# Expert outputs written to rows of their own and merged by pairs, and the early dense blocks sent through the tile lists

**Profile.** How to read it: one execution, slowest core, us unless ns; L and a number is a source line. 1 busy time by engine, 2 the same in 40 slices (tenths; PEclk the granted TensorE clock), 3 DMA queues, 4 the chain that set the end, 5 groups by cost and what they waited for, 6 DMA issues and landing times.

```text
span 1568.0 us, 21109 instructions
## 1 busy us (share of the span) xinstructions
PE 1201.0 (77%) x6086; PEld 1008.9 (64%) x6087; DVE 798.4 (51%) x2598; ACT 424.9 (27%) x794; POOL 1024.7 (65%) x1040
## 2 busy tenths in 40 slices
PE   0366888888876887778887877797779587868788
PEld 0255777777765765666666766586658475756677
DVE  6744555566564554545544645464537353634334
ACT  5302222223222323233223322232313222311122
POOL 6556556565667777777777767776776666676740
PEclk9889999899997888889878978897989797979999
DMA  9655454545545555564556555565555565567653
GB/s 333 207 184 179 148 158 142 177 140 166 175 118 153 155 146 152 138 179 133 173 135 175 162 152 138 158 167 160 137 160 152 154 168 138 148 152 199 171 145 94
DMA packets 149747, 251.81 MB, mean 161 GB/s; under 512 B 25088, under 2 KB 86784, under 8 KB 149504
## 3 DMA queue, kind: packets, MB, share of 16 engines
q0 software_dynamic: 55536, 126.90, 31.8%
q1 hardware_dynamic: 90832, 120.25, 23.9%
q10 hardware_dynamic: 3264, 3.28, 0.6%
HBM read 212.09 MB, written 38.24 MB: 160 GB/s over the span
## 4 chain that ended last, share of the span: by engine, by line
PE 35%; another core or an unknown queue 22%; DVE 20%; issue 13%; POOL 5%; DMA 2%; ACT 2%; DVEq 2%; SPq 0%; POOLq 0%; ACTq 0%
PE bank L828 10%; PE bank L904 8%; PE bank L930 7%; DVE agg L1177 4%; POOL ring L584 3%; DVE onehot L1118 3%; DVE heap L1294 3%; PE bank L938 2%; PE bank L857 2%; PE bank L859 2%; PE bank L816 2%; ACT heap L689 1%; PE bank L954 1%; DMA heap<-in_x 1%
## 5 line engine op out<-in xcount | busy, mean ns | idle before, releaser
L584 POOL DMA_INDIRECT ring<-feature_table,src_sb x768 | 748.0, 974 | 389.3 <-issue 206.7
L828 PE MATMUL bank<-ring,onehot 128*128 128x257 f32 x1568 | 429.9, 414 | 99.0 <-issue 46.9
L828 PEld LDWEIGHTS bank<-ring,onehot 128*128 128x128 f32 x1568 | 321.7, 209 | 170.4 <-issue 121.1
L904 PE MATMUL bank<-row_t,heap 128*128 128x128 f32 x1520 | 224.9, 302 | 78.5 <-DVE heap L1294 39.6
L904 PEld LDWEIGHTS bank<-row_t,heap 128*128 128x128 f32 x1520 | 206.6, 214 | 93.9 <-issue 93.3
L1294 DVE TENSOR_TENSOR heap<-bank,b_sb 128x512 f32<-128x512 f32 x127 | 87.7, 690 | 327.0 <-remote 264.3
L930 PE MATMUL bank<-heap 128*128 x760 | 216.9, 427 | 32.8 <-issue 23.2
L751 ACT ACTIVATE heap<-heap 128x512 f32<-128x512 f32 x127 | 80.2, 632 | 482.8 <-DVE heap L1294 360.3
L930 PEld LDWEIGHTS bank<-heap 128*128 128x128 f32 x760 | 153.8, 212 | 70.1 <-issue 50.1
L1177 DVE SCALAR_TENSOR_TENSOR agg<-bank,in_first,agg 128x257 f32 x196 | 94.5, 482 | 142.9 <-remote 98.2
L744 ACT ACTIVATE row_t<-bank,gb_sb 128x128 f32<-128x128 f32 x190 | 76.5, 453 | 235.1 <-remote 191.4
(11 more groups left out here) (162 smaller groups left out, 1244.7 us busy)
## 6 DMA issues: line engine op xcount, KB each, us to landing
heap<-in_w SPq DMA_DIRECT2D x270, 256.0 KB
ring<-feature_table,src_sb POOLq DMA_INDIRECT x768
row<-expert_rows SPq DMA_DIRECT2D x95, 129.0 KB
xf<-in_x SPq DMA_DIRECT2D x49, 128.0 KB
ff<-feature_table SPq DMA_DIRECT2D x49, 128.0 KB
out<-xf SPq DMA_DIRECT2D x45, 128.0 KB
feature_table<-heap SPq DMA_DIRECT2D x6, 896.0 KB
heap<-in_w SPq DMA_DIRECT2D x4, 1024.0 KB
```

Of the source, the lines that this page charges most:

```text
L584: pool.indirect_dma_start(ring[:, q * GT + i, 0:D], None, x if t < RAW else table, bass.IndirectOffsetOnAxis(src_sb[:, k:k + 1], 0)).then_ ...
L828: last = pe.matmul(bank[t % 2][:, 0:D + 1], onehot[:, q, i, :], ring[:, q * GT + i, :], start=(i == 0), stop=(i == GT - 1))
L904: last = pe.matmul(hidden_b[:, c * P:(c + 1) * P], w1_of[w][:, k, c * P:(c + 1) * P], turned[:, k, :], start=(k == 0), stop=(k == DK - 1))
```

**Timings so far.**

- median of the runs: 1565.93 us
- profiled execution, its time: 1569.79 us
- its span in the trace: 1568.0 us
- granted TensorE clock, mean: 0.882
- TensorE (PE) busy: 1201.0 us, 77%
- GpSimd (POOL) busy: 1024.7 us, 65%
- VectorE (DVE) busy: 798.4 us, 51%
- ScalarE (ACT) busy: 424.9 us, 27%
- moved by DMA: 251.81 MB, mean 161 GB/s

**Computes.**

```python
# 100000 edges src -> dst; dst is sorted
h = layernorm(x)
agg = segment_sum(h[src], dst)                 # 6250 x 256
x1 = x + h @ W_self + (agg / max(degree, 1)) @ W_neigh + b
n = layernorm(x1) * gamma + beta
top_vals, top_idx = top_k(n @ Wr + br, 2)      # 2 of 8 experts per node
w = softmax(top_vals)
y = sum over the two chosen e of w_e * (gelu(n @ W1[e] + b1[e]) @ W2[e] + b2[e])   # hidden width 512
out = x1 + y
```

**Patch.**

1. `DENSE_BLOCKS` is empty: all blocks but the last are routed into lists. The first list comes after block 4, not 8. There are 103 tiles, not 95.
2. A tile's weighed rows no longer add into `out`. Row 2n or 2n + 1 of a new table `node_rows` belongs to the first or second expert of node n, and a plain scatter writes it. A scatter waits for those before the last one only.
3. x1 is not stored; it stays in the place of the block's sums. A merge loads the pair of rows of each node of a block, adds the two, adds x1, and stores the block. Merges of blocks whose tiles are surely done are planned into the loop, two steps apart, with both additions on VectorE. The rest follow after the last tile, the first addition on GpSimd and the second on VectorE, three beside each expert of the last dense block.
4. A list first gives each expert its full tiles but one, and then the ones held back. This takes more small chained operations per list (up to 20, not 12). A check at six of the lists makes sure that the planned merges come late enough; otherwise a slow second pass runs.
5. W1 of the last dense block is loaded from ScalarE's queue. Empty tiles read one of 16 spare places.

```diff
-DENSE_BLOCKS = (0, 3, 6, 9)
+DENSE_BLOCKS = ()
+MERGE_CLAIMS = ((28, 12), (32, 16), (36, 20), (40, 24), (42, 28), (46, 32))
+MERGE_BUFFERS = 10
+MERGE_BEHIND = 6
-FIRST_LIST = 8
+FIRST_LIST = 4
...
+    merges = []
+    at = 0
+    for n, upto in (*MERGE_CLAIMS, (NB - 2, NB - 2)):
+        c = [n for n, _ in lists].index(n)
+        at = max(at, tile_at["add"][lists[c][1] - 1] + 4)
+        for m in range(len(merges) and merges[-1][0] + 1, upto + 1):
+            if m not in DENSE_BLOCKS:
+                merges.append((m, c, at if c < len(lists) - 1 and at < NG else None))
+                at += 2
...
+            def load_pair(i):
+                n, c, at = merges[i]
+                k = merge_buffer[i]
+                if k >= 2:
+                    sp.wait_ge(summed, NG)
+                io, base = merge_io[k]
+                sp.wait_ge(io, base + 32 * merge_use[i])
+                tiles_put(hold, main, lists[c][1])
+                b = NB - 1 - n
+                sp.dma_start(merge_b[k], node_rows[2 * P * b:2 * P * (b + 1), :].rearrange("(p c) d -> p (c d)", c=2)).then_inc(io, 16)
...
+            def store_merged(i):
+                k = merge_buffer[i]
+                sp.wait_ge(merged, i + 1)
+                io, _ = merge_io[k]
+                sp.dma_start(nodes(out, NB - 1 - merges[i][0]), merge_b[k][:, 0:D]).then_inc(io, 16)
...
-            def add_rows(S, j):
-                hold(S.y_added, 16 * j)
+                    tiles_put(hold, S, max(j - 1, 0))
...
                 hold(S.y_set, j + 1)
-                pool.indirect_dma_start(out, bass.IndirectOffsetOnAxis(row[S.slot(j, XR)][:, D + 1:R].bitcast(I32), 0),
-                                        y_out[S.slot(j, XY)][:, :], None, compute_op=ALU.add).then_inc(S.y_added, 16)
+                pool.indirect_dma_start(node_rows, bass.IndirectOffsetOnAxis(row[S.slot(j, XR)][:, D + 1:R].bitcast(I32), 0),
+                                        y_out[S.slot(j, XY)][:, :], None).then_inc(S.y_put[S.slot(j, 2)], 16)
...
+            for i in range(STAGE_MERGES, len(merges)):
+                add_pair(i)
...
+                after(dve.tensor_scalar(given[:, :], fresh[:, :], -1.0, 0.0, ALU.add, ALU.max))
+                after(dve.tensor_tensor_scan(upto[:, 1:], ones[0:1, 0:NE], given[:, :], 0.0, ALU.mult, ALU.add))
...
+            def add_pair(i):
+                k = merge_buffer[i]
+                io, base = merge_io[k]
+                dve.wait_ge(io, base + 32 * merge_use[i] + 16)
+                dve.tensor_tensor(merge_b[k][:, 0:D], merge_b[k][:, 0:D], merge_b[k][:, D:2 * D], ALU.add).then_inc(halved, 1)
+
+            def add_x1(i):
+                m = merge_b[merge_buffer[i]][:, 0:D]
+                dve.wait_ge(halved, i + 1)
+                dve.tensor_tensor(m, m, x1_of(main, merges[i][0]), ALU.add).then_inc(merged, 1)
...
                 for e in dense_in(t - 1):
                     dense_sum(e)
+                    for i in merges_beside(e):
+                        add_x1(i)
...
+                for i in merges_in(t):
+                    add_pair(i)
+                    add_x1(i)
```

More of the change, by code:

```diff
@@ L112, in plan @@
     tile_at["add"] = [max(tile_at["add"][:j + 1]) for j in range(len(tight))]
-    return done_at, block_at, dense_at, lists, tile_at, list_of, order
+    merges = []
[7 more added lines that the diff above has]
+                at += 2
+    return done_at, block_at, dense_at, lists, tile_at, list_of, order, merges
 def build(nc, x, src, dst, w_self, w_neigh, b_gnn, gamma, beta, w_r, b_r, w1, b1, w2, b2, out):
@@ L129, in build @@
     assert first_of[-1] == NB and NG % GS == 0 and NJ_ALL <= P and DK == 2 and NE == 8
-    done_at, block_at, dense_at, lists, tile_at, list_of, order = plan(NB, NG, NE)
+    done_at, block_at, dense_at, lists, tile_at, list_of, order, merges = plan(NB, NG, NE)
     NJ = len(list_of)
@@ L133, in build @@
     UNITS = EARLY + NJ
+    merge_buffer = [i % 2 if at is not None else i % MERGE_BUFFERS for i, (n, c, at) in enumerate(merges)]
+    merge_use = [merge_buffer[:i].count(merge_buffer[i]) for i in range(len(merges))]
+    STAGE_MERGES = len([at for n, c, at in merges if at is not None])
     unit_of_tile = [order.index((True, j)) for j in range(NJ)]
@@ L250, in build @@
         upto = sb("upto", [1, NE + 1])
+        given = sb("given", [1, NE])
+        rest_upto = sb("rest_upto", [1, NE + 1])
         handed = sb("handed", [1, NE])
@@ L261, in build @@
         two_shares = sb("two_shares", [P, 2])
-        acc = [dst_i[:, a * D:(a + 1) * D].bitcast(F32) for a in range(2)]
-        dense_t = dst_i[:, 2 * D:2 * D + DK * P].bitcast(F32).rearrange("p (k t) -> p k t", k=DK)
+        dense_t = dst_i[:, 0:DK * P].bitcast(F32).rearrange("p (k t) -> p k t", k=DK)
         assert 2 * D + DK * P <= NT
+        pair = sb("pair", [P, 2 * D])
+        ring_flat = ring[:, :, :].rearrange("p a b -> p (a b)")
+        merge_b = [dst_i[:, DK * P:DK * P + 2 * D].bitcast(F32), pair[:, :]]
+        merge_b += [ring_flat[:, k * 2 * D:(k + 1) * 2 * D] for k in range(MERGE_BUFFERS - 2)]
+        snap = sb("snap", [1, len(MERGE_CLAIMS), NE])
+        late = sb("late", [1, len(MERGE_CLAIMS) + 1])
         row = [sb(f"row{s}", [P, R]) for s in range(XR)]
@@ L366, in build @@
             sem(n) for n in ("d_hidden", "d_biased", "d_gelu", "d_result", "d_sum", "d_share", "d_out"))
+        halved, merged = sem("halved"), sem("merged")
+        merge_io = [(s, 16) for s in x_in] + [(sem(f"merge_io{k}"), 0) for k in range(MERGE_BUFFERS - len(x_in))]
         LAST = NB - 1
@@ L385, in early_in, with merges_in, merges_beside, tiles_put @@
             return [u for u in range(EARLY) if dense_at[step][u] - ahead == t]
-        def stores_of(slot, n):
-            return len([m for m in range(n + 1) if m % XF == slot and m not in DENSE_BLOCKS])
+        def merges_in(t, ahead=0):
+            return [i for i in range(STAGE_MERGES) if merges[i][2] - ahead == t]
+        def merges_beside(e):
+            return range(STAGE_MERGES + 3 * e, min(STAGE_MERGES + 3 * (e + 1), len(merges)))
+        def tiles_put(hold, S, count):
+            if S.planned:
+                for k in range(2):
+                    hold(S.y_put[k], 16 * ((count + 1 - k) // 2))
+            else:
+                hold(S.y_put[0], 16 * count)
+        def x1_of(S, n):
+            return agg[:, NB - 1 - n, 0:D] if S.planned else agg[:, bass.ds(n, 1), 0:D].rearrange("p o d -> p (o d)")
         def dense_in(t):
@@ L452, in close_lists @@
                     ends = load_values(mybir.EngineType.SP, end_i[0:1, e0:e0 + 4], NE * CAP - P, **unchecked)
-                    for end in ends:
-                        sp.dma_start(rows_tab[bass.ds(end, P), :], empty_row[:, :]).then_inc(S.ends_out, 16)
+                    for e, end in enumerate(ends):
+                        sp.dma_start(rows_tab[bass.ds(end, P), :], empty_row[:, e % 2, :]).then_inc(S.ends_out, 16)
                 sp.wait_ge(S.ends_out, 16 * NE)
[L457 to L463, removed]
             def load_early_w1(u):
@@ L472, in load_rows @@
                 s = S.slot(j, XR)
-                hold(S.y_added, 16 * S.freed(j, XR))
-                at, = load_values(mybir.EngineType.SP, list_i[0:1, bass.ds(j, 1), 1], NE * CAP, **unchecked)
+                tiles_put(hold, S, S.freed(j, XR))
+                at, = load_values(mybir.EngineType.SP, list_i[0:1, bass.ds(j, 1), 1], NE * CAP + (EMPTY - 1) * P, **unchecked)
                 sp.dma_start(row[s][:, :], rows_tab[bass.ds(at, P), :]).then_inc(S.row_in[s], 16)
@@ L494, in _ @@
                     sp.dma_start(b2_sb[:, :, :], b2.broadcast_to([P, NE * D]).rearrange("p (e d) -> p e d", e=NE)).then_inc(b_in, 16)
-                for n in routed_in(t, "store"):
-                    store_x1(main, n, NB - 1 - n)
+                if 2 * HK + 2 <= t < 2 * HK + 2 + EMPTY:
+                    i = t - (2 * HK + 2)
+                    sp.dma_start(rows_tab[NE * CAP + i * P:NE * CAP + (i + 1) * P, :], empty_row[:, i % 2 * 2, :]).then_inc(trash_out, 16)
+                for i in merges_in(t, -1):
+                    store_merged(i)
+                for i in merges_in(t, 2):
+                    load_pair(i)
                 for n in blocks_in(t, "turn", 2):
@@ L511, in _ @@
                     if c > seen:
+                        if c == len(lists) - 1:
+                            sp.wait_ge(trash_out, 16 * (EMPTY + 1))
                         all_placed(main, lists[c][0])
@@ L517, in _ @@
                     load_rows(main, j)
-            for e in range(NE):
-                load_w1(e)
+            for i in range(STAGE_MERGES, len(merges) + MERGE_BEHIND):
+                if i < len(merges):
+                    load_pair(i)
+                if i >= STAGE_MERGES + MERGE_BEHIND:
+                    store_merged(i - MERGE_BEHIND)
             sp.wait_ge(d_sum, 2 * (EARLY + NE))
-            sp.dma_start(nodes(out, 0), xf[LAST % XF][:, :]).then_inc(d_out, 16)
```

(93 more changed lines are left out.)

94 lines of the change are left out of this document (49 added, 45 removed).

**Effect.** New time over old: 1.0137, so slower.

The changed kernel takes 1587.09 us (median of 10 runs, 1578.94 to 1599.54), the kernel before beside it 1566.76 us (10 runs, 1557.85 to 1578.16). The ratio is 1.0137 with a 95% interval of 1.0096 to 1.0178: 1.4% slower, where 4% faster was forecast. The profiled execution has a span of 1589.8 us.

What follows compares the result with a forecast made beforehand. The prediction took TensorE to pace the loop of 196 groups, with GpSimd close behind. From 1566 us it took 65 for TensorE's work and 10 for both engines lighter, added 15 for merges: 1506 us, range 1465 to 1548 us.

Steps and rivals of the forecast that it cites:

- Step 1: Loop, early stretch: 32 dense units' 138.1 us of matmuls go, TensorE gets 95 us less net, about 65 us off the end.
- the takeover by the gatherings: Early loop, TensorE 86% busy: gatherings on GpSimd soon become the limit, so only about 65 of 95 us come off.
- Step 2: Loop: 8 added tiles at 4.65 us of TensorE each, 37 us in all, counted inside the net 95 us.
- Step 3: Loop, GpSimd: plain scatters near 1.02 us replace adding ones at 1.65 us, about 50 us less; 10 us gained.
- Step 4: Final stretch: of some 48 merges about 30 fit the loop, some 17 follow the last tile; 15 us added.
- The rival that the prediction named: Whole kernel: engine latencies hold the loop, only 15 us off; end merges cost 35 us; 1586 us; slower by over 1%: 0.07.

**Why the prediction was wrong.**

**The main cause.** The prediction took TensorE for the engine that paces the loop, and so counted about two thirds of the matmul time that it took away as gained. But the 32 early dense units (a unit is one block of 128 nodes through one expert) ran nearly for free: with them alone taken out, the kernel before took 1537.2 us and not 1569.1 us, 32 us less for 138 us of matmuls. What comes back by relieving TensorE is the time for which GpSimd, which gathers the rows, was waiting for it, and that was little. Such a wait isn't seen in the page's busy shares: 65% for GpSimd stood beside 77% for TensorE, and the gaps ahead of GpSimd's transfers aren't counted as busy. The changed kernel then lost more than these 32 us: 23 us for the tiles that replace the units, 17 us with the new scatters and the longer handing out, and 11 us for the merges at the end.

**What paces the loop in its middle** is less sure. In the kernel before, GpSimd's 257.3 us busy, 67.3 us of gaps of 0.30 us ahead of nearly every transfer and 26.0 us of waits whose end the profile has no name for fill 350.6 of 359.7 us, and it waits for TensorE for 9.3 us only. In every unnamed wait of over 0.4 us the product of TensorE that the gathering needs had ended before GpSimd fell idle. So the pace is likely set by the stream of GpSimd's transfers. It isn't set by the time that their rows take on GpSimd, for 19 us less of it left the stretch as long as it was, and whether it is by what moves the data behind them is not shown. No run changed TensorE's work in this stretch.

**Step 1, the removal of the 32 dense units and its share on the path.** This is the step that failed. The matmuls were sized rightly (138 us); less the 8 tiles in their place and the like, 95 us were to come off TensorE, and 65 us of them off the end. The units alone, before any tile replaced them, gave back 32 us (24 to 35 us by the interval), 1.0 us for each unit of 4.3 us. The loop gathers 196 groups of edges, one per step. Between groups 16 and 48, 73 us of TensorE's busy time went and 29 us came back: GpSimd's wait for TensorE fell from 38.4 to 2.5 us, and its unnamed wait grew by 7 us. The prediction had named the takeover by the gatherings, but put it far too late.

**Step 2, the tiles in their place.** They were priced by TensorE, at 37 us of matmuls inside the 95 us. They cost 23 us of the time (1559.8 us for the old kernel with all but the last block in lists, against 1537.2 us without the early units or the tiles for them). GpSimd's price for them, 8 adding scatters at 1.95 us and 8 scatters into the expert rows at 1.31 us, gaps included, is 26 us; two thirds of the 37 us of TensorE make 25 us, so the size of this term was right and the run doesn't tell which price is the true one. Tiles in place of dense units gained 9 us (ratio 0.9948 [0.9921, 0.9975]), not 65.

**Step 3, GpSimd relieved by about 50 us through plain scatters, 10 us of it gained.** The price of a scatter was right: 1.65 us went to 1.02 us. The gain wasn't there. With plain scatters the gathering behind one often waits about 2 us; over the whole kernel such unnamed waits right behind a tile's scatter came to 84 us, where the kernel before had 27 us. In 48 groups of the middle, GpSimd's busy time was 257.5 us with accumulating scatters and 238.8 us with plain ones, and its unnamed wait 24.9 and 46.0 us, in kernels otherwise alike; both took 363 us for it. Over the whole kernel, without merges, it took 7 us longer with the plain scatters (1576.4 against 1569.3 us, or 6 us by the ratios to the kernel before beside each).

**Step 4, the merges at 15 us on the tail.** This was about right: 11 us by the medians (1587.1 us with them, 1576.4 us without), 15 us by the ratios (1.0137 and 1.0044). The number that must wait for the last tile was put at 17, and is 22. The stretch behind the last group grew from 47.7 to 60.4 us, and is 49.7 us long without merges. The 22 merges left for the end share ten buffers, each of which must be loaded, added, stored and loaded again (`ring` and `dst_i` are the memory of some of them), and the chain of waits of the changed kernel has this near its end, in order of time (start, length, what): a store, a second store, the load of a pair into the place that this one frees, and another load.

```profile
1554.66 3.85 DMA out<-ring
...
1558.93 8.30 DMA out<-dst_i
1567.26 4.78 DMA dst_i<-node_rows
...
1574.57 4.35 DMA ring<-node_rows
```

The 26 merges planned into the loop cost nothing that the traces show: the last group's sums were added at 1529.4 us with them and at 1530.3 us without.

**What the prediction left out.** The longer handing out of tiles, 20 chained steps of VectorE for a list in place of 12, and the check at six of the lists had no price in it. With the old handing out, no check and no merges, the kernel took 1568.9 us in place of 1576.4 us, 7 us less.

**The sum as measured**, by the medians from the 1569.1 us of the kernel before that stood beside most of these runs: 32 us less for the dense units, 23 us more for the tiles in their place, 17 us more for the new scatters, handing out and the rest, 11 us more for the merges, which gives 1588 us in rounded terms; the changed kernel took 1587.1 us. These are differences along one chain of kernels, so they add up whatever their causes; what the sum shows is how large each part is, to within several us. Of the 17 us, the handing out with its check and the scatters account for 7 us each where each was undone alone. The intervals of these two (1.0003 [0.9979, 1.0027] and 1.0006 [0.9981, 1.0031], against 1.0044 [1.0013, 1.0074] with both) overlap a little, and both together weren't undone, so this split is likely rather than shown. What releases the gathering behind a plain scatter stays open too: it isn't TensorE's product, but the profile has no name for it, and no run looked into it.

The rival that the prediction named, latencies holding the loop so that only 15 us come off, and slow merges, came to 1586 us. Its time was right by accident: the exchange of dense units for tiles gave 9 us and not 15 us, the merges cost 11 to 15 and not 35 us, and 17 us that it didn't count came from the scatters, the handing out and the rest.

**What to carry to other kernels.**

Before you price work taken from one engine, look in one even stretch at whom each engine waits for, and not only at its busy share: add up its busy time, the gaps ahead of its operations and the waits that no other engine ends. An engine whose sum nearly fills the stretch is hardly held up by the others, however low its busy share stands on the page. What you can win by emptying another engine is about the time for which this one waits for it (38.4 us here, of which 29 us came back, for 73 us of work removed). See also whether a cheaper transfer really lets the next one start earlier, for its row can get shorter while the wait behind it grows. And take such a part out by itself before you build what is to replace it: one run showed that the dense units were worth 32 us.

**What the runs showed of the hardware.**

- A gathering or plain scatter of 128 rows takes, as a rule, 0.95 to 1.03 us of GpSimd and has a gap of 0.30 us ahead of it even when nothing holds it. An accumulating scatter takes 1.65 us. The plain scatter's advantage of 0.6 us came back as a wait of about 2 us ahead of many of the gatherings behind it: in all, 46.0 us of unnamed waits against 24.9 us in 48 groups.
- Where such a wait was over 0.4 us long, the product for which the gathering waits had already ended before it began: in 53 of 53 in the kernel before, 63 of 63 in the changed one. What they wait for is not known.
- The granted clock of TensorE followed its work. Between groups 16 and 48 it was 0.93 with the dense units (TensorE busy 190.51 of 228.20 us) and 0.75 without (117.54 of 199.50 us), that is, more of the stretch at 1.2 GHz and less at 2.4 GHz. The Trainium skill ("TensorE: Matmul & The Clock Gate", section Part 1: The HAM clock gate) has the clock at the lower level after idle stretches, and these two means fit it. The stretch was shorter all the same, by 29 us.
